# Operands of VectorE moved from SBUF to PSUM, and bn_aggr for six small instructions, in a two-layer transformer kernel

**Trace summary.** How to read it: one execution, slowest core, us unless ns; L and a number is a source line. 1 busy time by engine, 2 the same in 40 slices (tenths; PEclk the granted TensorE clock), 3 DMA queues, 4 the chain that set the end, 5 groups by cost and what they waited for, 6 DMA issues and landing times.

```text
span 547.5 us, 11883 instructions
## 1 busy us (share of the span) xinstructions
PE 462.2 (84%) x3563; PEld 350.7 (64%) x3563; DVE 401.7 (73%) x1123; ACT 302.1 (55%) x913; POOL 273.6 (50%) x276
## 2 busy tenths in 40 slices
PE   1898878998799879987999799979996886688991
PEld 1675665677567756775677467746774565568991
DVE  2356788868876897689768976897679946477663
ACT  3378626674467457745774577456744662234520
POOL 3366354465455455545554556455536523114564
PEclk9999979999899999999999999998999979699997
DMA  7799100000000000000000000000000000220000
GB/s 206 238 274 272 26 1 1 1 22 1 2 11 21 1 0 10 19 1 0 10 19 1 0 10 19 0 0 10 11 2 0 12 2 10 61 52 12 26 27 17
DMA packets 31280, 19.24 MB, mean 35 GB/s; under 512 B 3094, under 2 KB 29759, under 8 KB 31245
## 3 DMA queue, kind: packets, MB, share of 16 engines
q1 hardware_dynamic: 30092, 16.94, 12.4%
q0 software_dynamic: 1152, 1.87, 1.1%
HBM read 8.67 MB, written 10.63 MB: 35 GB/s over the span
## 4 chain that ended last, share of the span: by engine, by line
issue 29%; DVE 26%; PE 22%; POOL 16%; ACT 3%; DMA 2%; DVEq 1%; SPq 1%; POOLq 0%; ACTq 0%
POOL probs L715 5%; DVE negmax L1468 4%; PE pS L872 3%; PE pO L900 3%; PE pP L886 3%; DVE qrt L1460 3%; POOL out L753 2%; POOL rstd L683 2%; POOL rows_by_expert L743 2%; DVE hot L1586 2%; ACT probs L1198 2%; POOL qrope L710 2%; PE pQ L801 1%; POOL xb L690 1%; POOL krope L704 1%
## 5 line engine op out<-in xcount | busy, mean ns | idle before, releaser
L715 POOL TENSOR_TENSOR probs<-probs,rsums 128x1024 f32<-128x1024 f32 x64 | 121.6, 1899 | 123.7 <-DVE rsums L1475 123.6
L1198 ACT ACTIVATE probs<-pS,negmax 128x256 f32<-128x256 f32 x256 | 117.9, 475 | 56.6 <-PE pP L886 28.6
L1206 ACT ACTIVATE probsT<-pP 128x512 f32<-128x512 f32 x128 | 76.9, 601 | 62.9 <-PE pP L886 62.4
L1468 DVE TENSOR_REDUCE negmax<-pS 128x2 f32<-128x512 f32 x128 | 82.3, 683 | 18.6 <-PE pS L872 18.0
L886 PE MATMUL pP<-cst,probs 128*128 128x128 f32 x512 | 84.4, 289 | 7.1 <-POOL probs L715 3.9
L886 PEld LDWEIGHTS pP<-cst,probs 128*128 128x128 f32 x512 | 55.9, 143 | 37.9 <-issue 25.7
L872 PE MATMUL pS<-kd,qrope 64*128 64x256 f32 x512 | 75.8, 416 | 3.5 <-ACT probs L1198 3.2
L900 PE MATMUL pO<-probsT,V 128*64 128x256 f32 x512 | 70.5, 397 | 1.3 <-ACT oT L1212 0.7
L872 PEld LDWEIGHTS pS<-kd,qrope 64*128 64x128 f32 x512 | 45.9, 193 | 20.2 <-ACT probs L1198 6.7
L1460 DVE TENSOR_TENSOR qrt<-pQ,cst 128x512 f32<-128x512 f32 x64 | 43.9, 685 | 13.2 <-PE pQ L803 13.0
L801 PE MATMUL pQ<-xT_hi,wq_hi 128*128 128x256 f32 x128 | 42.9, 335 | 12.5 <-DVE qrt L1460 11.6
(11 more groups left out here) (281 smaller groups left out, 948.8 us busy)
## 6 DMA issues: line engine op xcount, KB each, us to landing
rows_by_expert<-empty SPq DMA_DIRECT2D x8, 990.0 KB, 11.5
x_in<-in_L_attn_x SPq DMA_DIRECT2D x8, 128.0 KB, 2.2
w<-in_L_ffn_W SPq DMA_DIRECT2D x1, 1024.0 KB
x_res<-in_L_attn_x SPq DMA_DIRECT2D x8, 128.0 KB, 2.1
probs<-rows_by_expert SPq DMA_DIRECT2D x15, 66.0 KB, 1.8
wq<-in_L_attn_Wq SPq DMA_DIRECT2D x1, 512.0 KB, 5.0
wo<-in_L_attn_Wo SPq DMA_DIRECT2D x1, 512.0 KB
kd<-rows_by_expert SPq DMA_DIRECT2D x7, 66.0 KB, 1.9
```

The lines of the kernel that those rows point to most:

```text
L715: g.tensor_tensor(probs[:, c % 2], probs[:, c % 2], rsums[:, c % 2, :].unsqueeze(2).to_broadcast([P, 2 * TT, N]), ALU.mult).then_inc(probs ...
L1198: s.activation(probs[:, pair % 2, k, :], pS[:, h, t * N:(t + 1) * N], ACT.Exp, bias=negmax[:, pair % 2, k:k + 1], accum_out=psums[:, pair ...
L1206: s.activation(probsT[:, c % 2, h, :], pP[:], ACT.Copy).then_inc((pTeven_ready, pTodd_ready)[h], 1)
L1468: v.tensor_reduce(negmax[:, pair % 2, h * TT:(h + 1) * TT], pS[:, h, :].rearrange("p (t k) -> p t k", k=N), AX.X, ALU.max, negate=True).th ...
```

**Starting point.**

- time, median of 3 runs: 549.66 us (548.78 to 549.84)
- span of the profiled execution: 547.5 us
- TensorE busy, instructions: 462.2 us (84%), 3563
- VectorE busy, instructions: 401.7 us (73%), 1123
- ScalarE busy, instructions: 302.1 us (55%), 913
- GpSimd busy, instructions: 273.6 us (50%), 276
- chain that ended last: issue 29%, VectorE 26%, TensorE 22%, GpSimd 16%

**Reference program.**

```python
x = _layernorm(x + _L0_attn_ref(x, ...))   # 16 query heads of 64, 4 key/value heads, rope, softmax
x = _layernorm(x + _L0_ffn_ref(x, ...))    # x and weight rounded to an FP6 grid, blocks of 32, then x @ w.T + bias
x = _layernorm(x + _L1_attn_ref(x, ...))   # attention within segments of 64 tokens, 8 heads, plus one over segment means
x = _layernorm(x + _L1_ffn_ref(x, ...))    # each token through the one expert of 8 that its router picks

def _layernorm(x, axis=-1, eps=1e-05):
    m = jnp.mean(x, axis=axis, keepdims=True)
    v = jnp.var(x, axis=axis, keepdims=True)
    return (x - m) / jnp.sqrt(v + eps)
```

**Patch.** Several tensors of VectorE's that lay in SBUF become slices of PSUM banks: the sums y of the layer norms (in place over TensorE's result), the powers of two, the rounded values and the block maxima of the quantisation, the logits and their followers in the routing, the row numbers of the scatter, and the raw value sums of the segment attention. Two instructions of the routing become one, and the instruction that writes slot becomes a copy. The mean and variance of a norm come from bn_aggr, one for each tile of tokens, instead of six small instructions for both; a third group with count and mean 0 and EPS * D as its sum carries the epsilon. VectorE's list is written out instead of looped. Semaphores follow, and TensorE's next writer of the bank pF waits for the normalised rows instead of the sum. The cut diff:

```diff
-        y = [sb(f"y{i}", [P, TT, D]) for i in range(2)]
-        stats = [sb(f"stats{i}", [P, TT, 6]) for i in range(2)]
-        both = [sb(f"both{i}", [P, TT, 2]) for i in range(2)]
-        gap = [sb(f"gap{i}", [P, TT]) for i in range(2)]
-        gap2 = [sb(f"gap2{i}", [P, TT]) for i in range(2)]
-        mean = [sb(f"mean{i}", [P, TT]) for i in range(2)]
-        var = [sb(f"var{i}", [P, TT]) for i in range(2)]
+
+        stats = [sb(f"stats{i}", [P, TT, 9]) for i in range(2)]
+        moments = [sb(f"moments{i}", [P, TT, 2]) for i in range(2)]
...
-        zstats = sb("zstats", [P, 2, 6])
-        zgap = sb("zgap", [P, 2])
-        zgap2 = sb("zgap2", [P, 2])
-        zboth = sb("zboth", [P, 2, 2])
-        zmean = sb("zmean", [P, 2])
-        zvar = sb("zvar", [P, 2])
+        zstats = sb("zstats", [P, 2, 9])
+        zmoments = sb("zmoments", [P, 2, 2])
...
-        pF = ps("pF", [P, TT * D])
+        f_bank = ps("f_bank", [P, 2 * TT * D])
+        pF = f_bank[:, 0:TT * D]
+
+        aux = f_bank[:, TT * D:2 * TT * D]
         pT = [ps("pT0", [P, 512]), ps("pT1", [P, 512])]
+
+        y = [pF[:].rearrange("p (t d) -> p t d", d=D), pT[0][:, 0:TT * D].rearrange("p (t d) -> p t d", d=D)]
+        logits, lg, lsub, hot = (pT[0][:, k * TT * E:(k + 1) * TT * E].rearrange("p (t e) -> p t e", e=E) for k in range(4))
+        where = pT[1][:, 0:TT * E].rearrange("p (t e) -> p t e", e=E)
+        row_no = pT[1][:, 4 * E:4 * E + TT]
...
+                g.memset(stats[i][:, :, 8:9], EPS * D).then_inc(eps_ready, 1)
+            g.memset(zstats[:, :, 8:9], EPS * D).then_inc(eps_ready, 1)
+            pool.wait_ge(eps_ready, 3)
+            pool.wait_ge(rows_zeroed, 13)
...
-                g.tensor_tensor(rstd[i][:], var[i][:], epow[:], ALU.pow).then_inc(rstd_ready[i], 1)
+                g.tensor_tensor(rstd[i][:], moments[i][:, :, 1], epow[:], ALU.pow).then_inc(rstd_ready[i], 1)
...
-                            pe.wait_ge(y_ready[0], n(b, 2, 0))
+                            pe.wait_ge(xa_ready[0], n(b, 2 * TT, 0))
...
-                zz, pp, cc, rr = z[:, 0:width], pw[:, 0:width], zc[:, 0:width], zr[:, 0:width]
+                zz, cc, rr = z[:, 0:width], zc[:, 0:width], zr[:, 0:width]
+
+                pp, near = aux[:, 0:width], pF[:, 0:width]
...
-                    step(v.scalar_tensor_tensor(rr, pp, -1.5 * 2.0 ** 20, cc, ALU.mult, ALU.add))
+                    step(v.scalar_tensor_tensor(near, pp, -1.5 * 2.0 ** 20, cc, ALU.mult, ALU.add))
...
-                    step(v.tensor_tensor(cc, rr, zz, ALU.subtract))
+                    step(v.tensor_tensor(cc, near, zz, ALU.subtract))
                     step(v.scalar_tensor_tensor(cc, pp, 1.0 / 16, cc, ALU.mult, ALU.is_le))
-                    step(v.tensor_tensor(cc, cc, pp, ALU.mult))
-                    step(v.scalar_tensor_tensor(rr, cc, -1.0 / 8, rr, ALU.mult, ALU.add))
+                    step(v.tensor_tensor(cc, pp, cc, ALU.mult))
+                    step(v.scalar_tensor_tensor(rr, cc, -1.0 / 8, near, ALU.mult, ALU.add))
...
-            def statistics(b, k, addend=None):
+            def moments_of(i, done):
+
+                for t in range(TT):
+                    v.bn_stats(stats[i][:, t, 0:6], y[i][:, t, :]).then_inc(stats_ready[i], 1)
+                if done == 1:
+                    dve.wait_ge(eps_ready, 3)
+
+
+                dve.wait_ge(stats_ready[i], TT * done)
+                for t in range(TT):
+                    v.bn_aggr(moments[i][:, t, :], stats[i][:, t, :]).then_inc(mv_ready[i], 1)
+
+            def statistics(b, k):
 
                 i, j, done = k // 2, k % 2, rounds(b, k, 1) + 1
-                if k < 3:
-                    if j or not first(b):
-
-                        dve.wait_ge(xa_ready[i], rounds(b, k, TT))
-                    dve.wait_ge(xb_ready[i], n(b, (2, 1)[i], j + 1))
-                    v.tensor_tensor(y[i][:], addend, xb[i][:], ALU.add).then_inc(y_ready[i], 1)
+                if j or not first(b):
+
+                    dve.wait_ge(xa_ready[i], rounds(b, k, TT))
+                dve.wait_ge(xb_ready[i], n(b, (2, 1)[i], j + 1))
+                v.tensor_tensor(y[i], y[i], xb[i][:], ALU.add).then_inc(y_ready[i], 1)
                 dve.wait_ge(y_ready[i], done)
-                for t in range(TT):
-                    v.bn_stats(stats[i][:, t, :], y[i][:, t, :]).then_inc(stats_ready[i], 1)
-
-
-                dve.wait_ge(stats_ready[i], rounds(b, k, TT) + TT)
-                v.tensor_tensor(gap[i][:], stats[i][:, :, 1], stats[i][:, :, 4], ALU.subtract).then_inc(gap_ready[i], 1)
-                v.scalar_tensor_tensor(both[i][:, :, 1], stats[i][:, :, 2], EPS * D, stats[i][:, :, 5], ALU.add,
-                                       ALU.add).then_inc(both_ready[i], 1)
-                dve.wait_ge(gap_ready[i], rounds(b, k, 2) + 1)
-                v.scalar_tensor_tensor(gap2[i][:], gap[i][:], 0.25, gap[i][:], ALU.mult, ALU.mult).then_inc(gap_ready[i], 1)
-                v.tensor_tensor(both[i][:, :, 0], stats[i][:, :, 1], stats[i][:, :, 4], ALU.add).then_inc(both_ready[i], 1)
-                dve.wait_ge(gap_ready[i], rounds(b, k, 2) + 2)
-                v.scalar_tensor_tensor(var[i][:], both[i][:, :, 1], 1.0 / D, gap2[i][:], ALU.mult, ALU.add).then_inc(mv_ready[i], 1)
-                dve.wait_ge(both_ready[i], rounds(b, k, 2) + 2)
-                v.tensor_scalar(mean[i][:], both[i][:, :, 0], 0.5, None, ALU.mult).then_inc(mean_ready[i], 1)
+                moments_of(i, done)
 
             def normalise(b, k, dst):
                 i, done = k // 2, rounds(b, k, 1) + 1
-                dve.wait_ge(mean_ready[i], done)
+                dve.wait_ge(mv_ready[i], TT * done)
...
-                    v.scalar_tensor_tensor(dst[:, t, 0:D], y[i][:, t, :], mean[i][:, t:t + 1],
+                    v.scalar_tensor_tensor(dst[:, t, 0:D], y[i][:, t, :], moments[i][:, t, 0:1],
                                            rstd[i][:, t:t + 1].to_broadcast([P, D]), ALU.subtract, ALU.mult).then_inc(xa_ready[i], 1)
...
-                            ins = v.scalar_tensor_tensor(y[1][:, t, :], T0[:, t * D:(t + 1) * D], xrow[:, t, D:D + 1],
+                            ins = v.scalar_tensor_tensor(y[1][:, t, :], y[1][:, t, :], xrow[:, t, D:D + 1],
...
-                        statistics(b, 3)
+                        dve.wait_ge(y_ready[1], B + 1)
+                        moments_of(1, B + 1)
...
-                    quantise(flat(xa0[:]), None, amax[:], scale[:], rscale[:], quant, b, TT * D, (c,))
+                    quantise(flat(xa0[:]), None, aux[:, 0:TT * NBLK], scale[:], rscale[:], quant, b, TT * D, (c,))
...
-                    v.tensor_tensor(vG[:], T1[0:GH * NSEG, P:2 * P], bvg_bc[0:GH * NSEG, :], ALU.add).then_inc(vraw_ready, 1)
+                    raw = T1[0:GH * NSEG, P:2 * P]
+                    v.tensor_tensor(raw, raw, bvg_bc[0:GH * NSEG, :], ALU.add).then_inc(vraw_ready, 1)
                     dve.wait_ge(vraw_ready, n(b, 1, 1))
-                    v.tensor_tensor(vG[:], vG[:], segblock, ALU.mult).then_inc(G_ready, 1)
+                    v.tensor_tensor(vG[:], raw, segblock, ALU.mult).then_inc(G_ready, 1)
...
-                        mark(v.tensor_tensor(lg[:], T0[:, 0:TT * E].rearrange("p (t e) -> p t e", e=E), every(br_bc[:]), ALU.add))
-                        mark(v.tensor_reduce(lmax[:], lg[:], AX.X, ALU.max))
-                        mark(v.tensor_tensor(lsub[:], lg[:], token(lmax[:]), ALU.subtract))
+                        mark(v.tensor_tensor(lg, logits, every(br_bc[:]), ALU.add))
+                        mark(v.tensor_reduce(lmax[:], lg, AX.X, ALU.max))
+                        mark(v.tensor_tensor(lsub, lg, token(lmax[:]), ALU.subtract))
                     else:
 
-                        mark(v.tensor_scalar(hot[:], lsub[:], 0.0, None, ALU.is_ge))
-                        mark(v.tensor_tensor(hot[:], hot[:], every(rank), ALU.mult))
-                        mark(v.tensor_reduce(hmax[:], hot[:], AX.X, ALU.max))
+                        dve.wait_ge(lexp_ready, n(b, 1, 1))
+                        mark(v.scalar_tensor_tensor(hot, lsub, 0.0, every(rank), ALU.is_ge, ALU.mult))
+                        mark(v.tensor_reduce(hmax[:], hot, AX.X, ALU.max))
                         if last_batch(b):
-                            mark(v.tensor_tensor(onehot[:], hot[:].unsqueeze(2).to_broadcast([P, TT, 2, E]),
+                            mark(v.tensor_tensor(onehot[:], hot.unsqueeze(2).to_broadcast([P, TT, 2, E]),
                                                  hmax[:].unsqueeze(2).unsqueeze(3).to_broadcast([P, TT, 2, E]), ALU.is_equal))
                         else:
                             if not first(b):
                                 dve.wait_ge(posp_ready, n(b, 1, 0))
-                            v.tensor_tensor(chosen[:, 1:1 + TT, :], hot[:], token(hmax[:]), ALU.is_equal).then_inc(chosen_ready, 1)
-                            mark(v.tensor_tensor(spot[:], hot[:], token(hmax[:]), ALU.is_equal))
```

(107 more changed lines are left out.)

**Predicted.** The prediction took TensorE as fullest engine, with 49.4 us of work a batch, on a chain of waits through VectorE. It expected 2 us a batch over eight batches, 16 us, plus 2 us in the tail: 532 us, range 521 to 544.

**Effect.** Run time went down by 6.9%.

The changed kernel takes 510.8 us (median of 4 runs, 510.38 to 512.53) beside 549.75 us for the kernel before, run with it: a ratio of 0.9306 with a 95% interval of 0.9273 to 0.9339. That is 39 us less, where about 18 us less was forecast.

The account below looks back on a forecast made before the run.

Parts of the forecast that it names:

- about 18 us less was forecast: Whole kernel: 16 us less over eight batches and 2 us less in the tail, giving 532 us.
- TensorE is the fullest engine: Steady stretch: TensorE busy 55.68 of 62 us, VectorE 50.46; TensorE works 49.4 us a batch and idles about 5.6.
- VectorE is often late for it: Much of TensorE's idle time is waiting: 16.4 us for the rope product, 14.3 us for the normalised rows.
- about 6 us less to do in a batch: Each batch: routing, norms, fewer waits and the loop's branch together take 6 us off VectorE's work.
- The waits of the two routing instructions: Hot and slot, 1474 and 1497 ns: a PSUM operand ends waits for GpSimd, saving 20 us of VectorE over 15 instructions.
- The saving by bn_aggr: Norms: six instructions of 161 ns become two of like length, saving 0.6 us 36 times, 22 us of VectorE.
- 3 to 4 us on the chain only 2 us a batch would show: Each batch: of 6 us off VectorE, 3 to 4 lie on the chain; TensorE's 49.4 us of work limits the gain.
- The tail's 2 us: The tail of the kernel was to become 2 us shorter, besides the 16 us over eight batches.
- equal worth, 1.3 us each time: Routing's hot and slot: each of 15 instructions was to save the same 1.3 us of VectorE.
- part of about 1 us a batch: Fewer waits in quantisation, normalisation and routing together were to bring about 1 us of VectorE a batch.

**Why the time fell, and by more than forecast.**

**The main cause: VectorE no longer waits for GpSimd, on a chain without slack.** A VectorE instruction with two inputs in SBUF that came while GpSimd's 1.9 us multiply ran ended only with that multiply: slot at 257.57 us beside 257.55 us. The same instruction took 0.16 us where it started 0.02 us ahead of the multiply. With the moves to PSUM and the routing's shorter list alone (bn_aggr and the written-out loop taken out of the changed kernel) the time was 521.3 us beside 550.3 us for the kernel before: 29 of the 39 us. Slot put back in that kernel made it 535.9 us, and the quantisation's tensors put back in the changed kernel made 519.9 us of 510.8 us. The rest is bn_aggr, 6.4 us (517.2 us without it), and the written-out loop, 4.1 us (521.3 us when the loop also goes).

This agrees with the Trainium skill, page "SBUF — State Buffer", section "SBUF: two separate sides": VectorE and GpSimd share a pair of SBUF ports as an exclusive lock, and whichever starts first keeps it for the whole instruction. The same section of the Trainium skill names VectorE instructions with two SBUF inputs and those in a two-port mode. The one-input instructions of the quantisation lost time too: 0.78 and 0.70 us in SBUF beside GpSimd, 0.28 and 0.29 us in SBUF where GpSimd stood still, 0.42 and 0.43 us in PSUM.

**Point by point.**

- That TensorE is the fullest engine, and that VectorE is often late for it, was right: TensorE's idle time in a batch fell from 5.74 to 2.40 us.
- That VectorE would have about 6 us less to do in a batch was right as a sum, 43.91 to 37.61 us (over the whole kernel 401.7 to 351.3 us), and in part by luck. The waits of the two routing instructions were sized well: 20 us over the kernel, where putting them back added 12.3 and 8.8 us of busy time. The saving by bn_aggr was put at 22 us and was 13.0 us. The quantisation (7.5 us), the loop (2.4 us) and the one long wait of vG (3.2 us) made up for it.
- The step that failed is the next one, that of 3 to 4 us on the chain only 2 us a batch would show, as TensorE with 49.4 us of work couldn't follow. A batch went from 54.99 to 50.92 us, 4.07 us less, and the six batches up to the seventh kL (the product that opens a batch here) took 26.9 us less. There was room for it: by the prediction's own figures TensorE idled 5.6 us of a 55 us batch, more than the 3 to 4 us, and it still idled 2.40 us after. VectorE's run from the first sum to the second normalisation had no slack, so the 3.70 us cut from it (18.48 to 14.78 us) came through whole.
- The tail's 2 us was too small: the two last parts, from the seventh kL on, fell from 60.30 to 52.58 us and from 60.77 to 58.92 us, 9.6 us in all. 3.2 us of it is one instruction, vG, which took 3.45 us before and 0.28 us after; TensorE waited 3.50 us for it before and 0.33 us after. The granted clock in the first of these parts rose from 0.86 to 0.94.
- Two instructions with equal excess were given equal worth, 1.3 us each time. The multiply by the rank put back alone costs 2.6 us in all (513.4 us), since VectorE would wait 1.75 us for TensorE's output projection at that place anyway.
- Slot's worth was over its excess. Put back together with the six small instructions and the loop it cost 14.5 us (535.9 against 521.3 us). Its wait of about 1.54 us in each of six batches is 9.3 us; in the seventh it didn't wait. Most of the rest is TensorE's clock, which after 1.91 us of idle time dropped to 0.77 on average (part of the stretch at 1.2 GHz) in three of five batches, each such stretch about 1.2 us longer, and in the sixth cost 0.9 us. The Trainium skill, page "TensorE: Matmul & The Clock Gate", section "What's actually happening", has the idle engine at 1.2 GHz. Here a batch with the same idle time kept 1.00, so idle time alone doesn't tell.
- The prediction had no term for that clock. In the kernel before it fell at the same place in two of six batches (7.43 and 7.45 us at 0.77, against 6.22 us at 1.00), and in the changed kernel in none: 2.4 of the 39 us.
- Slot put back alone cost nothing (510.9 us): with bn_aggr and the written-out list VectorE gets to it before GpSimd's multiply starts. So the parts of the change don't add up from any one order of undoing them.
- The saving by bn_aggr was sized by summed durations, 0.6 us a norm. The six overlapped each other: without bn_aggr the stretches behind the two sums of a batch grew by 0.32 and 0.44 us and the batch by 0.43 us (51.34 against 50.91 us). It was worth 13.0 us of VectorE's busy time instead of 22 us, and 6.4 us of the kernel's.
- The quantisation was thought of as part of about 1 us a batch, with the normalisation and the routing. Put back alone it costs 9.1 us (519.9 us), 1.20 us a batch.

What stays open: how the 14.5 us between the kernel before (550.3 us) and the one with the six instructions, the loop and slot put back (535.9 us) divide by cause. The quantisation, vG and the multiply by the rank are in it, but their prices come from other surroundings and weren't measured in this one. By place the two profiled executions tell it: 6.0 us in the quantisation of six batches, 2.8 us in the same batches between kL and the first sum, 6.7 us between the seventh kL and the eighth, where vG lies, and 1.2 us ahead of the first kL. Behind the second normalisation 2.1 us went the other way, as the clock fell there in four batches instead of two.

**What to carry to other kernels.**

Where VectorE and GpSimd run side by side, compare the longest and the shortest time of each small VectorE instruction: one that takes 0.16 us at one time and 1.7 us at another, and ends with a GpSimd instruction, is a wait that a PSUM operand (or an earlier start) removes. What it is worth is read from the stretch after it: nearly nothing where the engine then waits for TensorE anyway, all of it and perhaps a clock drop on top where TensorE waits for the engine. Small dependent instructions are to be priced from start to start and not by their durations.

**What the hardware showed that wasn't expected.**

A blocked instruction can wait through several GpSimd instructions. In the kernel before, VectorE's and then GpSimd's timeline, once in the last turn:

```profile
435.31 3.45 DVE L1535 TENSOR_TENSOR vG<-vG,cst 16x128 f32<-16x128 f32 x1
```

```profile
434.38 0.96 POOL L743 DMA_INDIRECT rows_by_expert<-xrow,slot  x1 [0.30 <-issue]
435.36 1.90 POOL L715 TENSOR_TENSOR probs<-probs,rsums 128x1024 f32<-128x1024 f32 x1
437.21 0.73 POOL L690 TENSOR_TENSOR xb<-xa,bout_bc 128x256 f32<-128x256 f32 x1
437.89 0.72 POOL L710 TENSOR_TENSOR qrope<-qrt 128x256 f32<-128x256 f32 x1
```

The instruction, otherwise 0.28 us, ended at 438.76 us, 0.15 us after the last of GpSimd's. Its record starts 0.05 us before GpSimd's multiply, in the last 0.03 us of the indirect DMA instruction, and yet it waited. Slot, with a lead of 0.02 us on the multiply and in the last 0.05 us of GpSimd's power, didn't. So who comes first can't be told from the records at this distance. In the changed kernel the instruction reads PSUM and takes 0.28 us there too, and TensorE's wait for it shrinks. TensorE's timeline, in the kernel before and then in the changed one:

```profile
438.91 0.21 PE L970 MATMUL pT<-kG,qG 128*4 128x16 f32 x2 [3.50 <-DVE vG L1535]
```

```profile
406.61 0.20 PE L965 MATMUL pT<-kG,qG 128*4 128x16 f32 x2 [0.33 <-DVE vG L1531]
```

PSUM isn't free where nothing contends: the 128x128 form of the instruction that clips the powers of two took 227 ns in SBUF during the setup and 299 ns in PSUM. The 128x256 form took 0.29 us in SBUF in the last turn, where GpSimd stood still, and 0.43 us in PSUM at any time: a price of 0.14 us. Beside GpSimd it took 0.70 us in SBUF, so the move gained 0.27 us there.
